# A state-space layer between two expert layers: the recurrence by groups of four tokens

**Profiler page.** The page is one execution under the profiler, slowest core; times in us unless marked ns, Lnnn a source line. Parts: engine busy times, 40 slices in busy tenths (PEclk is TensorE's granted clock), DMA queues, the critical chain, the costliest instruction groups (busy, mean ns, idle before and its releaser), DMA issues. The chain is left out here.

```text
span 194.3 us, 2709 instructions
## 1 busy us (share of the span) xinstructions
PE 156.8 (81%) x882; PEld 111.4 (57%) x882; DVE 104.1 (54%) x341; ACT 60.8 (31%) x144; POOL 87.4 (45%) x90
## 2 busy tenths in 40 slices
PE   6899689997999896866679777786898875899930
PEld 3134456357989642326448645665895355798920
DVE  1043955512455404696796799999927134152230
ACT  3311241313643401762564453431100031363300
POOL 2400002773036550569777974973300477106472
PEclk9999995799999999999999999999559999699995
DMA  5999960111001118700212010110101011000110
GB/s 146 335 371 328 465 245 5 52 42 41 3 14 41 42 44 233 200 0 0 56 54 57 0 54 20 37 54 0 56 0 54 17 54 46 21 0 29 44 41 27
DMA packets 17309, 16.16 MB, mean 83 GB/s; under 512 B 1520, under 2 KB 14448, under 8 KB 17264
## 3 DMA queue, kind: packets, MB, share of 16 engines
q1 hardware_dynamic: 15648, 13.11, 22.2%
q0 software_dynamic: 1280, 2.62, 4.6%
q10 hardware_dynamic: 368, 0.26, 0.5%
HBM read 12.59 MB, written 5.51 MB: 93 GB/s over the span
## 5 line engine op out<-in xcount | busy, mean ns | idle before, releaser
L759 PE MATMUL bank<-warm_in,ones_bf 128*128 128x512 bf16 x121 | 31.2, 396 | 3.7 <-DMA x<-x_scratch 1.6
L878 PE MATMUL bank<-xcT,w1s 128*128 128x160 f32 x128 | 21.6, 310 | 3.0 <-issue 2.9
L759 PEld LDWEIGHTS bank<-warm_in,ones_bf 128*128 128x128 bf16 x121 | 11.3, 102 | 20.6 <-issue 7.4
L889 PE MATMUL bank<-hT,w2s 128*128 128x160 f32 x128 | 21.2, 312 | 1.7 <-issue 1.7
L292 POOL DMA_INDIRECT xg<-x,tok x10 | 10.2, 1020 | 27.2 <-DVE tok L601 24.4
L339 POOL TENSOR_TENSOR zs<-z,st 128x512 f32<-128x512 f32 x8 | 14.2, 1769 | 15.3 <-DVE z L731 15.3
L878 PEld LDWEIGHTS bank<-xcT,w1s 128*128 128x128 f32 x128 | 18.4, 193 | 4.5 <-issue 3.4
L889 PEld LDWEIGHTS bank<-hT,w2s 128*128 128x128 f32 x128 | 19.0, 199 | 2.4 <-issue 1.6
L397 ACT ACTIVATE hT<-bank 128x320 f32<-128x320 f32 x32 | 13.4, 435 | 21.5 <-PE bank L878 15.8
L947 PE MATMUL bank<-g,zc 128*128 128x128 f32 x56 | 11.3, 284 | 8.9 <-issue 6.1
L292 POOL DMA_INDIRECT xg<-out,tok x10 | 10.1, 1006 | 16.1 <-DVE tok L601 13.3
(11 more groups left out here) (154 smaller groups left out, 297.4 us busy)
## 6 DMA issues: line engine op xcount, KB each, us to landing
xt<-x_turned SPq DMA_DIRECT2D x8, 256.0 KB, 5.8
w1s<-w SPq DMA_DIRECT2D x2, 1024.0 KB, 8.6
w2s<-w SPq DMA_DIRECT2D x8, 256.0 KB, 7.3
x<-x_scratch SPq DMA_DIRECT2D x8, 256.0 KB, 5.1
out<-x SPq DMA_DIRECT2D x8, 256.0 KB, 2.3
cl<-const_late SPq DMA_DIRECT2D x1, 256.0 KB, 5.8
ce<-const_early ACTq DMA_DIRECT2D x1, 254.0 KB, 4.8
xg<-x,tok POOLq DMA_INDIRECT x10
```

The costliest lines, as they stand in the source:

```text
L759: M(bank[to][:, :], ones_bf[:, :], warm_in[:, :], start=True, stop=True)
L878: ins = M(bank[4 + half][:, c * CAP:(c + 1) * CAP], w1s[:, i, ch * P:(ch + 1) * P], xcT[:, i * CAP:(i + 1) * CAP], start=True, stop=True)
L889: ins = M(bank[6 + i % 2][:, 0:CAP], w2s[:, i, c, :], hT[:, i % 2, c, :], start=(c == 0), stop=(c == FC - 1))
```

**Starting point.**

| what | value |
|---|---|
| measured time | 198.78 us, median of 3 (197.83 to 200.33) |
| profiled execution | 196.14 us, its span in the trace 194.3 us |
| PE / PEld busy | 156.8 us (81%) / 111.4 us (57%) |
| DVE / ACT / POOL busy | 104.1 / 60.8 / 87.4 us |
| mean granted TensorE clock | 0.936 of full speed |
| load of x1 from scratch starts | 72.44 us |
| first recurrence product | 80.37 us |
| first scan / last scan | 84.42 / 136.47 us |
| second gather starts | 152.88 us |

**Reference program.**

```python
def step(h, bu_t):                         # 128 circular states per batch
    Wh = jnp.fft.ifft(lambdas * jnp.fft.fft(h)).real
    h_new = Wh + bu_t
    return (h_new, h_new)
Bu = jnp.einsum('bsd,nd->bsn', u, B_w)
_, hs = jax.lax.scan(step, h0, jnp.swapaxes(Bu, 0, 1))
y = jnp.einsum('sbn,dn->bsd', hs, C_w) + D * u
...
# expert layer: 8 experts, at most 160 tokens each, tokens beyond that dropped
expert_idx = jnp.argmax(probs, axis=-1)
pos = jnp.cumsum(mask1, axis=0) - 1.0      # place of a token in its expert, in token order
h = jax.nn.relu(jnp.einsum('ecd,edf->ecf', expert_input, w1))
expert_output = jnp.einsum('ecf,efd->ecd', h, w2)
...
x = x + 0.5 * _L0_ffn_ref(_layernorm(x), gate_w, w1, w2)
x = x + _L0_attn_ref(_layernorm(x), a_params, B_w, C_w, D)
x = x + 0.5 * _L0_ffn_ref(_layernorm(x), gate_w, w1, w2)
```

**Patch.** The tokens of a batch are laid out with four successive tokens to a partition, so a tile `c` holds the tokens 4g+c. `group_sum` adds up the inputs of four tokens by four accumulated products with turned input tables `bkT`, `turn_sum` swaps the halves with a permutation matrix, and the scan runs over 128 groups, with the tables `c4` and `s4` (powers of the fourth power of the eigenvalue). The state carried into a group enters the outputs of its four tokens through the tables `gall` (for `zc`) and `hall` (for `zs`), the group's own tokens through `own_rows` and `cross_rows` (lag tables `kall`). The skip term and the gate are folded into the tables: each output row has 8 more columns with logits, `own` has another 8, which are multiplied by the standard deviation for the part of x1. GpSimd does nothing in the recurrence, `x2` is no longer turned, and the pieces of the second routing are batches 0-3, 4-6 and 7. The new tables are made in `turned_tables` and `lag_tables`. The first routing and the ranks follow the new token order.

```diff
...
-    PIECES = [[(0, NB)], [(0, 2), (2, 6), (6, NB)]]
+    PIECES = [[(0, NB)], [(0, 4), (4, NB - 1), (NB - 1, NB)]]
...
+    PITCH = D + E
+    OWN = PITCH + E
...
+        c4 = sb("c4", [P, P + 1])
+        s4 = sb("s4", [P, P + 1])
...
+        bk = sb("bk", [P, TB, D])
...
+        kall = sb("kall", [P, TB * PITCH])
+        own = sb("own", [P, OWN])
+        gall = sb("gall", [P, TB, PITCH])
+        g1 = gall[:, TB - 1, :]
+        hall = sb("hall", [P, TB, PITCH])
+        g2 = hall[:, TB - 1, :]
...
-            return rows[b * SEQ:(b + 1) * SEQ, :].rearrange("(c p) d -> p c d", p=P)
+            return rows[b * SEQ:(b + 1) * SEQ, :].rearrange("(p c) d -> p c d", c=TB)
...
+        def y_out(b):
+
+            at_ = 3 + 2 * (b % 2)
+            return banks[:, at_:at_ + 2, 0:2 * OWN].rearrange("p h (c k) -> p h c k", c=2)
...
-        dve_steps = steps("i0 i1 i2 i3 i4 d0 i5 i6 i7 i8 d1 i9 l0 f0 d2 o0 o1 o2 d3 p7 "
-                          "o3 d4 o4 p8 d5 o5 d6 o6 d7 o7 o8 o9")
+        dve_steps = steps("i0 i1 i2 i3 i4 d0 i5 i6 i7 i8 d1 i9 l0 f0 d2 o0 o1 o2 d3 "
+                          "o3 d4 o4 o5 d5 d6 o6 d7 o7 o8 o9")
...
-            def skip_product(b):
...
+            act.wait_ge(fin_ps, 1)
+            nc.scalar.copy(bkT[:, :, :], bank[0].rearrange("p (k n) -> p k n", k=TB))
+            nc.scalar.copy(kall[:, 0:2 * PITCH], bank[1][:, 0:2 * PITCH])
+            nc.scalar.copy(kall[:, 2 * PITCH:4 * PITCH], bank[6][:, 0:2 * PITCH])
+            nc.scalar.copy(own[:, 0:PITCH], bank[1][:, 0:PITCH])
+            nc.scalar.copy(own[:, PITCH:OWN], gate_c[:, 0:E]).then_inc(fin_sb, 1)
...
-            for i in range(-2, NB + 2):
...
+            def copy_uT(b):
+                act.wait_ge(uT_ps, b + 1)
+                if b >= 2:
+                    act.wait_ge(y_ps, b - 1)
+                nc.scalar.copy(uT[:, b % 2, :], bank[0]).then_inc(uT_sb, 1)
+
+            deviation(0)
+            normalise(0)
+            copy_uT(0)
+            deviation(1)
+            normalise(1)
+            deviation(2)
+            for i in range(NB):
                 if i + 2 < NB:
                     normalise(i + 2)
-                if i == NB - 1:
-                    act.wait_ge(wT_ps, 1)
-                    act.wait_ge(v_ps, NB - 1)
-                    nc.scalar.copy(uT[:, NB % 2, :], bank[0][:, :]).then_inc(wT_sb, 1)
-                if 0 <= i - 1 < NB - 1:
-                    copy_xT(i - 1)
+                if i + 1 < NB:
+                    copy_uT(i + 1)
+                if i + 3 < NB:
+                    deviation(i + 3)
...
+            def group_tables():
+
+                V.memset(c4[:, 0:1], 1.0)
+                V.memset(s4[:, 0:1], 0.0)
+                V.tensor_copy(c4[:, 1:2], ct[:, TB:TB + 1])
+                link(V.tensor_copy(s4[:, 1:2], st[:, TB:TB + 1]))
+                double(c4, s4, 0, 7)
+                V.memset(z[:, 0:1], 0.0)
+
+            def turned_tables():
+
+                dve.wait_ge(d_dcol, 16)
+                V.tensor_scalar(skip[:, 0:D], ident, dcol[:, 0:1], None, ALU.mult)
+                V.tensor_scalar(skip[:, D:PITCH], gate_c[:, 0:E], dcol[:, 0:1], None, ALU.mult).then_inc(skip_set, 1)
+                dve.wait_ge(tables, 3)
+                for k in range(1, TB):
+                    link(V.tensor_scalar(turned[:, 0:D], bq[:, :], st[:, k:k + 1], None, ALU.mult))
+                    link(V.scalar_tensor_tensor(bk[:, k, :], bk[:, 0, :], ct[:, k:k + 1], turned[:, 0:D],
+                                                ALU.mult, ALU.subtract))
+                    link(V.tensor_scalar(turned[:, :], g2, st[:, k:k + 1], None, ALU.mult))
+                    link(V.scalar_tensor_tensor(gall[:, TB - 1 - k, :], g1, ct[:, k:k + 1], turned[:, :],
+                                                ALU.mult, ALU.subtract))
+                    link(V.tensor_scalar(turned[:, :], g1, st[:, k:k + 1], None, ALU.mult))
+                    ins = V.scalar_tensor_tensor(hall[:, TB - 1 - k, :], g2, ct[:, k:k + 1], turned[:, :],
+                                                 ALU.mult, ALU.add)
+                    if k + 1 < TB:
+                        link(ins)
+                ins.then_inc(rows_set, 1)
...
+            group_tables()
+            turned_tables()
...
+            def turn_back(b):
+
+                dve.wait_ge(b_ps, b + 1)
+                if b >= 1:
+                    dve.wait_ge(j_ps, b)
+                V.tensor_tensor(vb[:, :], bank[1][:, 0:P], s4[:, 0:P], ALU.mult).then_inc(vb_r, 1)
+                V.tensor_tensor(va[:, :], bank[1][:, 0:P], c4[:, 0:P], ALU.mult).then_inc(va_r, 1)
+
+            def run(b):
+
+                dve.wait_ge(va_r, b + 1)
+                dve.wait_ge(j_ps, b + 1)
+                V.tensor_tensor_scan(z[:, 1:P + 1], va[:, :], bank[1][:, P:2 * P], 0.0, ALU.add, ALU.add).then_inc(z_r, 1)
+                dve.wait_ge(z_r, b + 1)
                 if b >= 2:
-                    dve.wait_ge(ssd_r, b - 1)
...
+                    dve.wait_ge(y_ps, b - 1)
+                V.tensor_tensor(zs[:, b % 2, :], z[:, 0:P], s4[:, 0:P], ALU.mult).then_inc(zs_r, 1)
+                V.tensor_tensor(zc[:, b % 2, :], z[:, 0:P], c4[:, 0:P], ALU.mult).then_inc(zc_r, 1)
+
+            def rate_rows(b):
+
+                dve.wait_ge(y_ps, b + 1)
+                link(V.tensor_tensor(by_half(lg_own[:, :, :]), y_out(b)[:, :, :, PITCH:OWN],
+                                     by_half(ssd[:, b, :].unsqueeze(2).broadcast_to([P, TB, E])), ALU.mult))
+                V.tensor_tensor(by_half(logits2[:, b * TB:(b + 1) * TB, :]), y_out(b)[:, :, :, D:PITCH],
+                                by_half(lg_own[:, :, :]), ALU.add).then_inc(lg2_r, 1)
 
             def add_back(b):
 
-                dve.wait_ge(y_ps, b + 1)
...
+                V.tensor_tensor(by_half(x2[:, b * TB:(b + 1) * TB, :]), y_out(b)[:, :, :, 0:D],
+                                by_half(x1[:, b * TB:(b + 1) * TB, :]), ALU.add).then_inc(x2_r, 1)
+
+            stats(0)
+            invert(0)
+            stats(1)
+            invert(1)
+            stats(2)
+            for i in range(NB):
+                turn_back(i)
                 if i + 2 < NB:
-                    stats(i + 2)
-                if 0 <= i < NB:
-                    dve.wait_ge(v_ps, i + 1)
-                    V.tensor_tensor(va[:, :], bank[4][:, :], ct[:, 0:SEQ], ALU.mult).then_inc(va_r, 1)
-                if i == NB - 1:
-                    mark(1, 1)
+                    invert(i + 2)
                 if i >= 1:
+                    rate_rows(i - 1)
                     add_back(i - 1)
-                if i + 2 < NB:
...
+                if i == ROUTE_FROM + 2:
+                    read_rank(1, 0)
...
+                run(i)
+                if i + 3 < NB:
+                    stats(i + 3)
...
+            mark(1, 1)
+            rate_rows(NB - 1)
+            mark(1, 2)
+            add_back(NB - 1)
+            read_rank(1, 1)
             make_hot(1, 1)
-            mark_last()
-            finish_last()
+            read_rank(1, 2)
...
-            def turn_x2(b):
-                pe.wait_ge(x2_r, b + 1)
-                if b >= 1:
-                    pe.wait_ge(xT_sb, b)
-                for c in range(TB):
-                    ins = nc.tensor.transpose(bank[1][:, c * P:(c + 1) * P], x2[:, b * TB + c, :], ident)
-                ins.then_inc(xT_ps, 1)
...
-            def gate_x2(b):
-                k = [b0 <= b < b1 for b0, b1 in PIECES[1]].index(True)
-                pe.wait_ge(xT_sb, b + 1)
-                if k >= 2 and b == PIECES[1][k][0]:
-                    pe.wait_ge(rank_read, piece(1, k - 2) + 1)
-                for c in range(TB):
-                    t = (b - PIECES[1][k][0]) * TB + c
-                    ins = M(bank[2 + k % 2][:, t * E:(t + 1) * E], xT[:, b % 2, c * P:(c + 1) * P], gate_c[:, 0:E],
-                            start=True, stop=True)
-                ins.then_inc(logits, 1)
...
+                nb = b1 - b0
                 pe.wait_ge(marked, piece(n, k) + 1)
-                q = bank[2 + k % 2][:, 0:wd * E].rearrange("p (e t) -> p e t", e=E)
+                pe.wait_ge(rank_set, 1)
+                if n == 1 and k >= 1:
+                    pe.wait_ge(rank_read, piece(1, k - 1) + 1)
+                q = rank_in(n, nb * TB)
                 for before in range(k):
                     last = (PIECES[n][before][1] - PIECES[n][before][0]) * TB - 1
-                    M(q, ones_bf[:, :], counted[n][before][:, :, last:last + 1].broadcast_to([P, E, wd]),
+                    M(q, ones_bf[:, :], counted[n][before][:, :, last:last + 1].broadcast_to([P, E, nb * TB]),
                       start=(before == 0), stop=False)
-                M(q, ones_bf[:, :], counted[n][k][:, :, :], start=(k == 0), stop=False)
-                M(q, tri_bf[:, :], chosen[n][k][:, :, :], start=False, stop=True).then_inc(ranked, 1)
```

(157 more changed lines are left out.)

248 lines of the change are left out of this document (72 added, 176 removed).

**Forecast.** PE was to bound the changed loop at about 6.0 us a batch: 17 us less by the last state rows, routing 9.5 instead of 7.7, perhaps 1 us gained and 0.5 lost in setup; net about 15, 184, said as 185 us, range 180.5 to 190.5.

**Outcome.** The edit saved 7.3% of the run time.

The changed kernel takes 186.37 us (median of 4, 182.43 to 191.94) where the kernel before took 198.31 us (median of 4, 196.84 to 200.33). The ratio is 0.927, 95% interval 0.9114 to 0.9425: faster. It leaves disturbed runs out on both sides, and so is not the quotient of the two medians. The profiled execution took 184.3 us, its span is 182.5 us beside 194.3 us of before.

A forecast was written before the change was run, and what follows sets the result against it.

The forecast's parts named there:

- PE bounds the loop, 3120 columns and four transposes, about 6.0 us a batch: Changed recurrence: PE is the bound; columns 5.25 us, with four transposes 5.7, with handoffs about 6.0 us a batch.
- the 0.3 us for handoffs: Changed recurrence, per batch: handoffs lift PE's 5.7 us of products and transposes to about 6.0 us.
- DVE was given up to 5.7 us a batch with routing: Changed recurrence: DVE needs some 4.5 us a batch plus about 1.2 for routing, so PE bounds the loop.
- the way to the slow side, a half clock in the loop: Recurrence: PE's clock halves, 5.7 us a batch become 11.4, kernel ends near 222 us; slower by over 2% given 0.02.
- The batch goes round the engines, and no engine is full: Old recurrence: each batch passes PE, ACT, POOL and DVE, 6.69 us; PE busy 36 of 47 us, DVE 40, POOL 37.
- The loop begins no later than before, setup costs 0.5 us and gives 1 back: Before the recurrence: no later start; x1 load and first-expert-stage DVE savings give perhaps 1 us, extra products take 0.5.
- The load with longer runs: Load of x1 before the recurrence: with DVE work taken out of the first expert stage, it gives perhaps 1 us.
- Routing after it grows to about 9.5 us: Second routing after the recurrence: about 9.5 us instead of 7.7, as DVE marks and spreads both pieces in a row.
- The sum: Whole kernel: 17 us gained in the recurrence, less routing and setup terms, net about 15 us, 184, said as 185.
- Gain 17 us forecast at the last read-out: End of the recurrence: the last state rows end at 128.2 us instead of 145.2, 17 us less.
- tail +1.8 forecast: From the recurrence's end to the second gather: routing takes about 9.5 us instead of 7.7.
- the second expert stage, forecast unchanged: Second expert stage, after the second routing: it stays as it was, with no gain or loss.

**Why the prediction was right, and where its terms were off.**

The forecast was 185 us, range 180.5 to 190.5, faster; measured 186.37 us, ratio 0.927. Direction, range and the mechanism of the loop were right. Two terms of the sum were too small on the side of the gain, two on the side of the losses, and they largely cancelled, which is luck.

- **Main cause.** The recurrence no longer goes round PE, ACT, GpSimd and DVE for each batch, it is bound by PE's own work, and so a steady batch takes 5.75 us instead of 6.69; from its first product to its last read-out the recurrence takes 46.0 us instead of 64.8. Shown by runs: 0.86 us more of PE work per batch moved the changed kernel's period from 5.75 to 6.61 us, while 512 more columns of work on DVE left it at 5.75 us.
- **A second part of the gain is the last batch.** Of the 18.8 us, 5.6 lie behind the last scan. In the kernel before PE had waited 1.8 us there, its clock was 0.50 from 136 us on, and the last read-out stood behind gate products in PE's queue, so that scan to read-out took 8.7 us. In the changed kernel the same stretch took 3.1 us at a clock of 1.00, with no gate products in it. By an estimate from these rows, the 8.2 us that PE worked at half clock, from 137 to 145.2 us, would have been about 4 at full clock. The forecast counted this in only by starting from 145.2 us, where the last read-out had ended. No run holds the clock and nothing else.
- **"PE bounds the loop, 3120 columns and four transposes, about 6.0 us a batch"**: right. The columns were counted at 5.7 us and the trace has 5.75, with PE busy in 47.00 of 47 us; the 0.3 us for handoffs was not needed, as every wait hid under other products. DVE was given up to 5.7 us a batch with routing, which would have been as much as PE; it was busy 31.83 of 47 us, 3.9 us a batch. The clock stayed 1.00 of full speed there, so the way to the slow side, a half clock in the loop, did not come. (Its price was also summed too low: eight batches at 5.7 us more are 46 us, which ends near 230 and not 222 us.)
- **"The batch goes round the engines, and no engine is full"**: right, and GpSimd's part was larger than the sum said. In the kernel before, a scan waited for `zs` on GpSimd (1.77 us), the read-out, the add-back and DVE's small statistics operations, in a row. With only the skip term's two operations taken off GpSimd the kernel before took 188.95 us, ratio 0.956, about half of the gain, its recurrence 57.5 us instead of 64.8. A 4-column operation that takes 0.16 us alone took 0.73 us while GpSimd multiplied. The Trainium skill, in "SBUF — State Buffer", section "Who interferes with whom", says that a DVE instruction with two SBUF inputs contends with a GpSimd instruction that reads SBUF; by that rule, the trace agrees for this operation: it has two such inputs and ended with GpSimd's. Two inputs are not what all stretched operations share: `split_i`, of 128x8 with one input, took 1.20 us instead of 0.17 and also ended with GpSimd's (125.96 and 125.94 us).
- But in the loop, taking GpSimd out was not needed once it was regrouped: with 3.1 us of GpSimd work a batch put back, the changed kernel kept its period of 5.75 us, and its recurrence took 46.4 us. The whole took 186.91 us, ratio 0.952, and that it took more than the changed kernel's 0.927 is not explained by the loop.
- **"The loop begins no later than before, setup costs 0.5 us and gives 1 back"**: this step failed. The load of x1 started 4.0 us later, 76.43 instead of 72.44 us, and in the five variants of the changed kernel 1.9 to 5.9 us later. The load with longer runs gave 0.6 us back: from its start to the first product of the recurrence it was 7.3 us instead of 7.9. The first token index came 4.1 us later, and the distance from it to the load stayed the same (40.5 and 40.6 us). PE waited 2.0 us for the first ranks, from 19.84 to 21.84 us, and in the windows its clock is half from there on. The wait and the windows of the changed kernel:

```profile
21.84 0.37 PE L817 MATMUL bank<-counted,ident_bf 128*128 128x256 bf16 x1 [2.01 <-issue]
...
20.00:27.00 7.00, 5.16 (x12) 2.94 (x13) 6.20 (x18) 1.02 (x5) 0.00 (x0) 0.55 1.29 443
```

  and of the kernel before, where the wait was 1.7 us:

```profile
20.00:27.00 7.00, 4.67 (x17) 2.48 (x17) 6.50 (x21) 2.75 (x9) 0.00 (x0) 1.00 1.40 443
```

  The 0.3 us more of this wait do not explain the clock. The changed kernel with GpSimd back in the loop had the same wait, and its clock held:

```profile
21.76 0.27 PE L848 MATMUL bank<-counted,ident_bf 128*128 128x256 bf16 x1 [2.01 <-issue]
...
20.00:27.00 7.00, 4.09 (x21) 2.87 (x22) 6.12 (x18) 2.48 (x11) 0.00 (x0) 1.00 1.34 443
```

  In this trace and two more whose clock held after a wait of 2.0 us (without the eight warm-up products of the second routing, and with 12 of the 18 DVE operations of the new tables moved into the first expert stage), the index came only 0.4 to 1.3 us later than before. But then PE idled later, in the first expert stage, and its clock fell there (0.50 at 49 to 53 us with GpSimd back), so the load of x1 still began at 75.5 to 77.2 us. The loss is shown; how it would be saved was not found, and no run held the clock in both places. Moving the tables did not save it: the copy of the first expert's output stayed 15.4 us behind the index.
- The Trainium skill, in "TensorE: Matmul & The Clock Gate", section "HAM oscillation — how this bites in real kernels", tells how waits of PE bring the clock down and make the work behind them slow. By that rule, the traces agree in part: half clock followed a wait in each place named here, but the same wait of 2.0 us left the clock at 1.00 in three traces.
- **"Routing after it grows to about 9.5 us"**: right in kind, undersized, 13.0 us. DVE's marking and spreading took 7.5 us from the last state rows to the last `hot_place`, where the last placing could start, against 4.8 us before. But eight warm-up products stood before it in PE's queue, at half the clock, 3.4 us, a term that the forecast had at nothing. With them left out the distance was 9.9 us. The kernel before has the same eight products: they took 1.9 us at full clock and had ended 0.6 us before the last `hot_place`, so there they cost nothing.
- **The sum.** Gain 17 us forecast at the last read-out, 15.4 seen there although the loop began 3.4 us late, so the recurrence itself became 1.8 us shorter than forecast; tail +1.8 forecast, +5.3 measured; the second expert stage, forecast unchanged, took 1.7 us less in the profiled runs (41.4 and 39.7 us), though 40.1 to 41.1 us in three variants in which it is the same. Net 15 forecast, of which 185 us kept 13.8; 11.8 in the spans.

**What to carry to other kernels.**

Find the chain that repeats, one iteration's start to the next one's, and price each hand-over on it; where no engine is full, work that leans on one engine can be the faster form even if that engine gets more of it, as here PE went from 35.84 to 47.00 us busy of 47 and a batch from 6.69 to 5.75 us. Then count what stands in each in-order queue before the first and the last step, at the clock of the moment: the same eight warm-up products between two steps of the tail took 1.9 us at full clock and were hidden, and took 3.4 us at half clock and held up the last placing. A cheap run that only takes a slow engine's side work away is worth doing before a rewrite: here it had about half of the gain (188.95 us, with the skip term left out and not done elsewhere).

**What the runs showed that was not expected.**

- DVE's small operations were stretched far past their own time while GpSimd worked: in the kernel before, `key` of 128x64 took 1.25 us and `split_i` of 128x8 took 1.20 us, where alone they take about 0.2 us.
- In the first expert stage DVE and ACT came back together, 1.3 to 1.4 us after GpSimd's last gather instruction ended, though PE's results for them were ready: at 47.81 and 47.84 us after an end at 46.41 with the new tables' work moved, at 47.05 and 47.09 us after 45.75 in the kernel before. The profile names an unknown queue as the releaser of the first. What it was is open. In the kernel before without the skip work DVE came back at 46.76 us, 0.6 us after the last gather, and ACT at 47.47. The copy of the first expert's output came 15.2 us behind the index in both kernels, but in the changed kernel DVE was busy up to it and not idle, and it was 14.5 us in the kernel before without the skip work and 17.0 us in the changed kernel without the eight warm-up products; what ties the copy to the index is not shown.
- A half clock was not paid once but moved: where it stayed at full in the first routing, it came after the next wait of PE. The start of the x1 load, 74.4 to 78.3 us in the traces of the changed kernel and its five variants, hardly followed the first token index, which came between 32.2 and 36.6 us.
